# Expert weights loaded and split in 28 pieces inside the attention steps, and the first steps of a language-model tower rebuilt

## The chip, the core and the metric

The kernel runs on one core of a Trainium2 chip. The metric is device time in microseconds (us), the median of several executions; a separate, profiled execution gives the trace. Engines are named as in the profile: PE (matmul) and PEld (its weight load), DVE (vector), ACT (scalar), POOL (GpSimd), SP (which here only issues transfers).

## What is computed

For 64 sequences of 128 token ids (8192 tokens, width 192), in float32:

```python
x = turns[ids]                                    # 8 numbers a token
emb = einsum('bstp,tpd->bsd', x[..., None] ** arange(5), poly) + pos
h = (emb - mean) * rsqrt(var + 1e-12) * gamma + beta
# attention on layernorm(h): 12 heads of 16, two score maps, one V
out = (softmax(q1 k1) - lam * softmax(q2 k2)) @ v1
h = h + (out * rsqrt(mean(out**2) + 1e-6) * norm_w) @ W_proj + b_proj
# feed-forward on layernorm(h): top-1 of 4 experts, hidden 768
h = h + (gelu(xn @ W1[e] + b1[e]) @ W2[e] + b2[e])   # e = argmax(xn @ Wg + bg)
```

## The kernel before, in words

Tokens are taken in 32 groups of 256 (`NG`, two blocks of 128 each). The attention part is a software pipeline written out by hand: `over_steps` runs steps -4 to 36 on every engine, each step has 12 slots, and the plans (`PE_PLAN`, `ACT_PLAN`, `DVE_PLAN`, `POOL_PLAN`) give each task a slot and an offset, so that in step s a task of offset o works on group s + o. Every engine runs its own list in program order and waits on semaphores. A group passes through about nine steps:

- offset 4 and 3: POOL gathers the rows of `turns` (two indirect transfers, "gather", L587) and forms powers ("PW"); PE turns them (F1), ACT copies `powersT`, PE multiplies (F2); DVE adds positions (E1), takes statistics and e1 (E2); POOL takes a root ("R1", L503 and L505) and makes h0 and hb, the first residual, in three operations ("H0", L596, L602, L604).
- offset 2: POOL's `roots` (L517 to L525, at slot 0 of every step) turns the variances of three layernorms of three different groups into scales, by one power of six columns (L522), and nb; ACT applies them (`xh0` at slot 2, `xh1` at slot 4, L1017), POOL makes the low halves ("XL", L530 and L532), PE turns the result (F3), ACT copies `xT`, and PE makes Q and K (F4 to F6, L722) and V. Numbers are held as pairs of float16 (high and low), so ACT copies the high half (`qkh`) and DVE subtracts for the low (`qkl`, L1317). SP sends Q and K through memory (`qk_dram`) to restack the heads.
- offset 0 to -2: PE makes scores (S, L785), DVE takes negated maxima (L1191), these are turned (NM0, NM1), copied by ACT (`nmT`) and sent by SP into an extra row of Q (two transfers for each block, L429); PE makes scores again with the maximum in them (T, L798), ACT takes exponentials (`probs`, L945), PE multiplies with V (L825). In program order the T of slot 4 is followed by F2, the product of slot 4, and RK.
- offset -2 to -5: KO (turned products), division and difference on DVE (o1, o2, oo), another normalization, projection, second residual h1 (from hb, L1345), third layernorm (xn3), the choice of expert, the row number (`slot_i`, slot 6), and POOL's "scatter" of the finished row into `routed` (slot 7, L567).

After step 36 DVE forms a table of tiles (256 rows of one expert each), SP writes pads and loads tiles, and 35 tiles run through the chosen expert's weights (L863, L875), as pairs of float16.

In before, hb holds the residual of all 64 blocks. In step 32, slot 4, when 24 blocks of it are used up, ACT issues five transfers (`load_expert_weights`, L908 to L919): the empty row block, and all of W1 and W2 (5376 KB; W1's last 64 rows go in twice) into that part of hb. In steps 33 and 34 ACT makes the eight float16 high halves (`expert_weights` of ACT), in steps 34, 35 and after step 36 DVE makes the eight low halves (`expert_weights` of DVE, L1147 and L1151); W2's go where the K stacks were. The first tile's products wait for all eight (`ffn_set`).

Set-up of constants: SP loads what the first steps need, ACT issues 14 more loads in step -3 (`load_constants`), DVE prepares in `prepare`: the Q, K, V weights in step -2, the fill of one K stack (L1098) and its V columns in each of steps -2, -1 and 0, and everything else in one block at the head of step 1 (L1104 to L1138).

Of the kernel before, what the change touches and what calls it, by code (L numbers as in the profile page):

```python
# [12 lines left out]
P = 128  # L13
# [29 lines left out]
STAGE = EXPERTS * 2 * HIDDEN + EXPERTS * HIDDEN // P * D  # L43
# [21 lines left out]
             "gather": (2, 4), "H0": (8, 3), "PW": (10, 4), "X3L": (4, -4)}  # L65
# [14 lines left out]
FIRST, LAST = -4, NG + 4  # L80
UNROLL = 3
# [62 lines left out]

def upto(groups, per):

    return per * max(0, min(groups, NG))

# [13 lines left out]
def build(nc, x, turns, poly, pos_table, ln_gamma, ln_beta, w_qkv1, w_qkv2, w_proj, b_proj, norm_w,  # L162
          lambda_1, lambda_2, xpos, wg, bg, w1, b1, w2, b2, out):
    ctx = ExitStack()
    with ctx:
# [62 lines left out]
        hb = sb("hb", [P, NB, D], F32)  # L228
# [59 lines left out]

        stage = hb[:, 0:STAGE // D, :].rearrange("p n d -> p (n d)")
        W1N, W2N = EXPERTS * 2 * HIDDEN, EXPERTS * HT * D  # L290
        stage1 = stage[:, 0:W1N].rearrange("p (e r h) -> p e r h", e=EXPERTS, r=2)
        stage2 = stage[:, W1N:W1N + W2N].rearrange("p (e n) -> p e n", e=EXPERTS)
        w1f = sb("w1f", [P, EXPERTS * 4 * HIDDEN], F16)
        w2f = Ks_all[:, :].rearrange("p c t n -> p (c t n)")
        w1s = w1f[:, :].rearrange("p (e r x h) -> p e r x h", e=EXPERTS, r=2, x=2)
        w2s = w2f.rearrange("p (e x n) -> p e x n", e=EXPERTS, x=2)
# [39 lines left out]
        def apart(eng, sem_, value):  # L336

            if isinstance(value, int):
                ge(eng, sem_, value)
            else:  # L340
                eng.wait_ge(sem_, value).then_inc(S["waits_apart"], 1)

# [20 lines left out]
        def _(sp):  # L363
# [16 lines left out]
            def step(at):  # L380
# [21 lines left out]
                if at.active(1):  # L402
                    apart(sp, S["scr_w1"], v_scr)
                    apart(sp, S["scr_w2"], v_scr)
                    stack(c, 1, (0, 1, 0))

# [55 lines left out]
        def _(pool):  # L462
# [44 lines left out]
            def roots(at):  # L507

                n = at.const - FIRST + 1
# [7 lines left out]
                pool.tensor_scalar(var[:, 0:2, :], mvs[:, :, :, 1], 1.0, 1e-5, ALU.mult, ALU.add).then_inc(S["var_set"], 1)  # L517
                pool.tensor_scalar(nb2[:, 0, :], mvs[:, 0, :, 0], -1.0, 0.0, ALU.mult, ALU.add).then_inc(S["nb2_set"], 1)
                ge(pool, S["sq_set"], upto(at.const - 2, GB))
                pool.tensor_scalar(var[:, 2, :], sumsq[:, :], 1.0 / D, 1e-6, ALU.mult, ALU.add).then_inc(S["var_set"], 1)  # L520
                pool.wait_ge(S["var_set"], 2 * n)
                pool.tensor_tensor(rs[:, :, :], var[:, :, :], mhalf[:, :, :], ALU.pow).then_inc(S["rs_set"], 1)  # L522
                pool.wait_ge(S["nb2_set"], 2 * n - 1)
                pool.wait_ge(S["rs_set"], n)
                pool.tensor_tensor(nb2[:, 1, :], nb2[:, 0, :], rs[:, 0, :], ALU.mult).then_inc(S["nb2_set"], 1)  # L525

# [12 lines left out]
            def slot_step(at, slot):  # L539
# [18 lines left out]
                if slot == 0:  # L558
                    roots(at)
# [15 lines left out]
                if due("R1"):  # L575
# [3 lines left out]
                          S["rs1_set"], 1e-12)  # L579
                if due("gather"):  # L580

                    off = POOL_PLAN["gather"][1]
                    c = at.par(off)

                    ge(pool, S["pw_ready"], at.val(off, 1, -2))
                    for b in range(GB):
                        pool.indirect_dma_start(  # L587
                            out=turn[:, c, b, :], out_offset=None, in_=turns,
                            in_offset=bass.IndirectOffsetOnAxis(ap=ids[:, at.val(off, GB, b):at.val(off, GB, b) + 1], axis=0))\
                            .then_inc(turns_in[c], 16)  # L590
                if due("H0"):
# [12 lines left out]
                    pool.tensor_tensor(hb[:, bass.ds(at.val(off, GB, 0), GB), :], h0[:, :, :], mid(bproj[:, :], GB),  # L604
                                       ALU.add).then_inc(S["hb_set"], 1)
                if due("PW"):
# [10 lines left out]
                        .then_inc(S["pw_ready"], 1)  # L617
                if due("X3L"):
# [23 lines left out]
        def _(pe):  # L642
# [48 lines left out]
            def task(at, name):  # L691
# [51 lines left out]
                elif base_name(name) == "KP":  # L743
                    ge(pe, S["oT_set"], at.val(off, 1, 1))
# [24 lines left out]
            def step(at):  # L769
                if at.it is None and at.const == 1:  # L770
# [40 lines left out]
            def weighted(at, w, off):  # L811

                c, b = at.par(off), w // 2
                if w == 0:
                    if at.const + off == 0:
                        pe.wait_ge(S["setup_dve"], 1)
                    ge(pe, S["v_set"], at.val(off, 1, 1))
# [23 lines left out]
            def expert_step(at):  # L841
# [9 lines left out]
                if at.it is None and at.const == 0:  # L851

                    pe.wait_ge(S["ffn_set"], 2 * EXPERTS)
# [30 lines left out]
        def _(act):  # L884
# [23 lines left out]
            def load_expert_weights():  # L908

                act.wait_ge(S["h1_set"], STAGE // D)  # L910

                act.wait_ge(S["small_set"], 5)
                nc.scalar.dma_start(routed[EXPERTS * CAP:ROWS].rearrange("(p j) w -> p j w", j=2), row[3][:, :, :])\
                    .then_inc(S["pads_out"], 16)
                nc.scalar.dma_start(stage1[:, :, 0, :], w1[:, 0:P, :].rearrange("e p h -> p e h")).then_inc(S["ffn_in"], 16)
                for r in (0, TAIL):
                    nc.scalar.dma_start(stage1[r:r + TAIL, :, 1, :], w1[:, P:D, :].rearrange("e p h -> p e h"))\
                        .then_inc(S["ffn_in"], 16)
                nc.scalar.dma_start(stage2.rearrange("p e (k d) -> p e k d", d=D),  # L919
                             w2.rearrange("e (k p) d -> p e k d", p=P)).then_inc(S["ffn_in"], 16)  # L920

            def expert_weights(at, slot):

                e = {(NG + 1, 8): 0, (NG + 2, 5): 1, (NG + 2, 7): 2, (NG + 2, 9): 3}.get((at.const, slot))
                if at.it is None and e is not None:
# [540 lines left out]
```

## Time and profile before

| | |
|---|---|
| three runs | 965.77, 964.1, 964.22 us; median 964.22 |
| profiled execution, its own time | 966.11 us |
| its span in the trace | 964.4 us |
| step 0 begins (POOL L517) | 49.68 us |
| step 3 begins | 103.65 us |
| step 32 begins | 628.08 us |
| first expert product (L863) | 707.17 us |

The profiled execution is 1.7 us longer than its span, and 1.9 us longer than the median of the runs.

### The profile page before, as it was taken

The numbers are of one execution on the slowest core, as the hardware profiler recorded it, in microseconds if no ns is written. First come the engines' busy times: TensorE is split into PE (matmuls) and PEld (weight loads), VectorE is DVE, ScalarE is ACT, GpSimd is POOL, SyncE is SP. The second block draws the span as 40 slices with busy tenths as digits, with TensorE's granted clock in tenths as the row PEclk, the third lists the DMA queues.
The fourth block names the chain that finished last, engine by engine and source line by source line (L and its number), as shares of the span: only waits on it lengthen the run. The fifth ranks groups of instructions, "written<-read, shape, count | busy, mean of one in ns | idle before, by whom it ended". The sixth has DMA issues, their size and how long they took to land.

```text
span 964.4 us, 35148 instructions
## 1 busy us (share of the span) xinstructions
PE 811.9 (84%) x11931; PEld 635.0 (66%) x11932; DVE 748.8 (78%) x2085; ACT 629.9 (65%) x1409; POOL 578.3 (60%) x974
## 2 busy tenths in 40 slices
PE   1658899998999999999998999845179999999994
PEld 0446667776767777777776777633168787788884
DVE  1677899999999999999999999744556666666663
ACT  0336788888888888888888888756244444445451
POOL 7875777887787788788788775335502322323232
PEclk9968999999999999999999999886579999999998
DMA  3274556765665765665665665472232222323220
GB/s 82 63 123 103 116 102 142 145 119 133 147 127 125 141 140 121 147 139 124 132 140 113 143 150 129 101 194 91 111 98 82 92 85 77 99 75 97 80 80 6
DMA packets 157315, 108.82 MB, mean 113 GB/s; under 512 B 17652, under 2 KB 146790, under 8 KB 157174
## 3 DMA queue, kind: packets, MB, share of 16 engines
q1 hardware_dynamic: 141554, 79.94, 37.0%
q0 software_dynamic: 9504, 19.68, 7.5%
q10 hardware_dynamic: 6116, 7.36, 2.7%
q8 instruction: 84, 1.38, 0.7%
q14 instruction: 57, 0.47, 0.2%
HBM read 59.91 MB, written 47.20 MB: 111 GB/s over the span
## 4 chain that ended last, share of the span: by engine, by line
PE 47%; DVE 17%; issue 11%; DMA 8%; ACT 6%; POOL 6%; SPq 3%; ACTq 0%; DVEq 0%; POOLq 0%
PE s_bank L863 6%; PE t_bank L863 6%; PE misc L722 6%; DMA Qs_all<-nmT 6%; PE o_bank L875 6%; PE misc L875 6%; DVE nm L1191 5%; PE misc L678 3%; DVE qkl L1317 3%; PE o_bank L825 3%; PE misc L686 3%; PE s_bank L785 3%; PE misc L738 2%; PE t_bank L798 2%; DVE bst L1156 1%
## 5 line engine op out<-in xcount | busy, mean ns | idle before, releaser
L945 ACT ACTIVATE probs<-t_bank 128x512 f32<-128x512 f32 x384 | 227.8, 597 | 95.9 <-PE t_bank L798 90.9
L1191 DVE TENSOR_REDUCE nm<-s_bank 128x4 f16<-128x512 f32 x384 | 253.4, 677 | 30.4 <-PE s_bank L785 29.6
L632 POOL DMA_INDIRECT out_dram<-xn,tokens x70 | 72.8, 1041 | 187.3 <-DVE xn L1438 176.0
L722 PE MATMUL misc<-xT,wqkv 128*128 128x256 f16 x960 | 128.6, 284 | 22.0 <-DVE o L1292 15.5
L722 PEld LDWEIGHTS misc<-xT,wqkv 128*128 128x128 f16 x960 | 92.0, 101 | 45.4 <-DVE o L1292 18.1
L567 POOL DMA_INDIRECT routed<-row,slot_i x64 | 64.0, 1000 | 65.4 <-DVE slot_i L1310 53.1
L785 PE MATMUL s_bank<-Ks_all,Qs_all 48*128 48x128 f16 x1536 | 78.2, 222 | 20.7 <-DVE nm L1191 20.6
L798 PE MATMUL t_bank<-Qs_all,Ks_all 49*128 49x128 f16 x1536 | 76.8, 220 | 17.8 <-DMA Qs_all<-nmT 13.4
L1420 DVE CAST Qs_all<-probs 128x512 f16<-128x512 f32 x105 | 47.1, 449 | 49.2 <-ACT probs L1059 49.2
L886 ACT ACTIVATE xT<-misc 128x768 f16<-128x768 f16 x50 | 41.9, 838 | 66.4 <-PE misc L678 66.4
L785 PEld LDWEIGHTS s_bank<-Ks_all,Qs_all 48*128 48x128 f16 x1536 | 44.4, 95 | 54.0 <-DVE nm L1191 34.4
L738 PE MATMUL misc<-ident,ot 128*128 128x128 f32 x384 | 72.1, 298 | 6.8 <-ACT nmT L886 3.5
L1422 DVE TENSOR_TENSOR Qs_all<-probs,Qs_all 128x512 f16<-128x512 f32 x105 | 73.1, 696 | 3.6
L587 POOL DMA_INDIRECT turn<-in_L_tok_turns_dram,ids x64 | 65.7, 1026 | 17.1 <-issue 17.1
L1317 DVE TENSOR_TENSOR qkl<-misc,qkh 128x512 f16<-128x512 f32 x96 | 64.5, 672 | 7.2 <-ACT qkh L886 7.2
L886 ACT ACTIVATE oT<-misc 128x768 f16<-128x768 f16 x49 | 39.5, 807 | 43.7 <-PE misc L678 43.7
L886 ACT ACTIVATE qkh<-misc 128x512 f16<-128x512 f32 x96 | 56.6, 589 | 16.3 <-PE misc L722 16.3
L798 PEld LDWEIGHTS t_bank<-Qs_all,Ks_all 49*128 49x128 f16 x1536 | 51.3, 96 | 23.0 <-DMA Qs_all<-nmT 16.0
L886 ACT ACTIVATE ot<-o_bank 128x384 f32<-128x384 f32 x128 | 64.3, 502 | 1.4 <-PE o_bank L825 1.4
L738 PEld LDWEIGHTS misc<-ident,ot 128*128 128x128 f32 x384 | 40.8, 144 | 27.3 <-ACT nmT L886 9.3
L875 PE MATMUL o_bank<-Ks_all,Qs_all 128*128 x648 | 58.1, 247 | 0.0
L522 POOL TENSOR_TENSOR rs<-var,mhalf 128x6 f32<-128x6 f32 x41 | 55.8, 1361 | 3.4
(188 smaller groups left out, 1994.2 us busy)
## 6 DMA issues: line engine op xcount, KB each, us to landing
Qs_all<-qk_dram SPq DMA_DIRECT2D x192, 96.0 KB
Ks_all<-qk_dram SPq DMA_DIRECT2D x192, 96.0 KB
row<-routed SPq DMA_DIRECT2D x35, 400.0 KB, 3.2
qk_dram<-qkh SPq DMA_DIRECT2D x32, 256.0 KB
qk_dram<-qkl SPq DMA_DIRECT2D x32, 256.0 KB
qk_dram<-qkh SPq DMA_DIRECT2D x32, 128.0 KB, 1.9
qk_dram<-qkl SPq DMA_DIRECT2D x32, 128.0 KB, 2.2
hb<-in_L_ffn_W_dram ACTq DMA_DIRECT2D x1, 2304.0 KB, 22.2
```

The source lines that it names most:

```text
L632: pool.indirect_dma_start(out=out.rearrange("b s d -> (b s) d"), out_offset=bass.IndirectOffsetOnAxis(ap=tokens[:, c, j:j + 1], axis=0), i ...
L722: mm = pe.matmul(m[:, half * GT:half * GT + GT], wqkv[:, r, part, t * P:t * P + P], xT[:, k, :], start=i == 0, stop=i == len(TERMS) - 1)
L738: mm = pe.transpose(m[:, c * P:c * P + P], ot[w % 2][:, c * P:c * P + P], ident[:, :])
L785: mm = pe.matmul(s_bank[a][:, i * P:i * P + P], Qs[at.par(off)][rows, p, n], Ks[at.par(off)][rows, p, n], start=True, stop=True)
L798: mm = pe.matmul(t_bank[a][:, i * P:i * P + P], Ks[at.par(off)][rows, p, n], Qs[at.par(off)][rows, p, n], start=True, stop=True)
L863: mm = pe.matmul(bank_[:, (t - 2 * k) * GT:(t - 2 * k + 1) * GT], w1f[:, bass.ds(at_w, P)], xe[at.par(0, 2)][:, ck, :], start=i == 0, stop ...
L875: mm = pe.matmul(y_bank[c][:, j * D:j * D + D], hid[:, c, x, k, j * P:j * P + P], w2f[:, bass.ds(e_down * (2 * HT * D) + (w * HT + k) * D, ...
L886: nc.scalar.activation(dst, src, ACT.Copy).then_inc(done, 1)
L945: nc.scalar.activation(probs[k % PROBS][:, :], t_bank[k % 2][:, :], ACT.Exp, scale=SCALE)\
L1191: V.tensor_reduce(nm[at.par(off)][:, b, k % 2, 4 * (cc // 2):4 * (cc // 2) + 4], s_bank[k % 2][:, :].rearrange("n (i m) -> n i m", i=4), A ...
L1317: V.tensor_tensor(qkl[:, 2 * t:2 * t + 2, :].rearrange("p t n -> p (t n)"), misc[BANK_OF[f"F{4 + t}"]][:, :], qkh[:, 2 * t:2 * t + 2, :].r ...
L1422: V.tensor_tensor(hid[:, c, 1, 2 * k:2 * k + 2, :], g, hid[:, c, 0, 2 * k:2 * k + 2, :], ALU.subtract).then_inc(S["hl_set"], 1)
```

## The change

W1 and W2 are cut into 28 pieces of 128 x 384 float32 (192 KB, seven for each expert). Piece n belongs to step n + 3: SP issues its load at the end of step n + 2 into one of two stage buffers (one transfer, two for eight of the pieces), ACT copies the high half at the head of slot 9, and POOL subtracts for the low half in slot 11, after PW and ahead of the next step's VL (which multiplies V by lambda) and `roots`. hb becomes a ring of eight groups, W2's halves get a buffer of their own. SP waits for the subtraction of piece n - 2 before it loads piece n.

In the first steps: `roots` is left out in steps -4 and -3, and in steps -2 to 2 works on two of the six columns; the gather of group 0 is at the head of step -4 and all others are one step earlier (offset 5); H0 of groups 0 to 2 is done by DVE in three operations; ACT issues the 14 loads before its first step; the K fills and what needs no loaded data go to DVE's step -4; the rest of the block of step 1 is spread over steps 0 to 2 (`prepare_between`).

```diff
 POOL_PLAN = {"SO": (1, -3), "VL": (0, 0), "scatter": (7, -5), "XL": (5, 2), "R1": (7, 3),
-             "gather": (2, 4), "H0": (8, 3), "PW": (10, 4), "X3L": (4, -4)}
+             "gather": (2, 5), "H0": (8, 3), "PW": (10, 4), "X3L": (4, -4)}
+ROOTS, ALL_ROOTS = FIRST + 2, 3
+H0_DVE = 3
...
+            def load_piece(n):          
+                e, k = divmod(n, PIECES)
+                ge(sp, S["ffn_set"], n - 1)
+                to = stage[:, n % 2, :]
+                if k < 2:
+                    parts = [(to, w1[e, 0:P, PIECE * k:PIECE * k + PIECE])]
+                elif k < 4:
+                    cols = w1[e, P:D, PIECE * (k - 2):PIECE * (k - 2) + PIECE]
+                    parts = [(to[0:TAIL], cols), (to[TAIL:P], cols)]
+                else:
+                    rows = w2[e, 2 * P * (k - 4):2 * P * (k - 4) + 2 * P]
+                    parts = [(to.rearrange("p (k d) -> p k d", d=D), rows.rearrange("(k p) d -> p k d", p=P))]
+                for into, of in parts:
+                    sp.dma_start(into, of).then_inc(S["ffn_in"], 16)
...
             def roots(at):
...
+                every = at.const >= ALL_ROOTS
+                k = 2 if every else 1
+                pool.tensor_scalar(var[:, 0:k, :], mvs[:, 0:k, :, 1], 1.0, 1e-5, ALU.mult, ALU.add).then_inc(S["var_set"], 1)
...
+                if every:
+                    ge(pool, S["sq_set"], upto(at.const - 2, GB))
+                    pool.tensor_scalar(var[:, 2, :], sumsq[:, :], 1.0 / D, 1e-6, ALU.mult, ALU.add).then_inc(S["var_set"], 1)
+                n_ = 3 if every else 1
+                pool.tensor_tensor(rs[:, 0:n_, :], var[:, 0:n_, :], mhalf[:, 0:n_, :], ALU.pow).then_inc(S["rs_set"], 1)
...
-                if slot == 0:
+                if slot == 0 and at.const >= ROOTS:
                     roots(at)
...
+                if (at.const, slot) == (FIRST, 0):
+                    gather(0)
                 if due("gather"):
+                    gather(at.const + POOL_PLAN["gather"][1])
-                if due("H0"):
+                if due("H0") and at.const + POOL_PLAN["H0"][1] >= H0_DVE:
...
+                    ge(pool, S["h1_set"], upto(at.const + off - KEEP + 1, GB))
...
+                if slot == SLOTS - 1 and piece_of(at) is not None:
+                    n = piece_of(at)
+                    pool.wait_ge(S["w1h_set"], n + 1)
+                    pool.tensor_tensor(piece_into(n, 1), stage[:, n % 2, :], piece_into(n, 0), ALU.subtract)\
+                        .then_inc(S["ffn_set"], 1)
...
-            def load_expert_weights():
-            def expert_weights(at, slot):
...
+                    if slot == 9 and piece_of(at) is not None:
+                        n = piece_of(at)
+                        act.wait_ge(S["ffn_in"], pieces_in(n))
+                        copy(piece_into(n, 0), stage[:, n % 2, :], S["w1h_set"])
...
+            load_constants()
             over_steps(act, step)
...
+                if at.const == FIRST:
+                    for c in range(3):
+                        V.memset(Ks[c].rearrange("p t n -> p (t n)").bitcast(I32), ONES16).then_inc(S["ones_set"], 1)
...
-                if at.const == 1:
+            def prepare_between(at, slot):
...
-                    if (at.const, slot) == (NG + 2, 4):
-                        expert_weights(0, 1)
-                    if (at.const, slot) == (NG + 3, 4):
-                        expert_weights(2, 3)
...
+                if slot == 8 and 0 <= at.const + 3 < H0_DVE:
+                    for b, done in ((0, "gm_set"), (1, "h0_set")):
+                        V.scalar_tensor_tensor(out=h0[:, b, :], in0=e1[:, b, :], scalar=rs1[:, 1, b:b + 1],
+                                               in1=beta[:, :], op0=ALU.mult, op1=ALU.add).then_inc(S[done], 1)
...
-            expert_weights(4, 5, 6, 7)
             dve.wait_ge(S["table_set"], 2)
```

## Rows read from the trace of the kernel before

**Rows 1.** The page, part 1 (busy, share), and windows, one stretch
```profile
PE 811.9 (84%) x11931; PEld 635.0 (66%) x11932; DVE 748.8 (78%) x2085; ACT 629.9 (65%) x1409; POOL 578.3 (60%) x974
...
651.90:664.30 12.40, 11.64 (x144) 7.85 (x144) 3.76 (x17) 8.47 (x15) 4.28 (x6) 0.60 0.49 151
```

**Rows 2.** Timeline of POOL: L517, the start of steps 18, 19 and 28
```profile
379.04 0.20 POOL L517 TENSOR_SCALAR var<-mvs 128x4 f32<-128x4 f32 x1
...
397.17 0.19 POOL L517 TENSOR_SCALAR var<-mvs 128x4 f32<-128x4 f32 x1
...
562.19 0.19 POOL L517 TENSOR_SCALAR var<-mvs 128x4 f32<-128x4 f32 x1
```

**Rows 3.** Timeline of step 19, ACT, DVE, PE and POOL
```profile
399.72 0.55 ACT L1017 ACTIVATE xn<-h,nb,rs 128x192 f32<-128x192 f32 x1 [0.43 <-POOL nb L525]
...
400.61 0.57 ACT L945 ACTIVATE probs<-t_bank 128x512 f32<-128x512 f32 x1
...
401.33 0.36 DVE L1292 TENSOR_TENSOR o<-misc,rc 128x192 f32<-128x192 f32 x1
...
401.47 0.39 PE L798 MATMUL t_bank<-Qs_all,Ks_all 49*128 49x128 f16 x8
...
401.74 0.91 PE L708 MATMUL misc<-poly_sb,powersT 40*128 40x192 f32 x4
...
406.96 1.01 POOL L567 DMA_INDIRECT routed<-row,slot_i  x1 [1.51 <-DVE slot_i L1310]
```

**Rows 4.** Timeline of step 18, slots 8 to 10, DVE and PE
```profile
391.02 0.34 DVE L1292 TENSOR_TENSOR o<-misc,rc 128x192 f32<-128x192 f32 x1
...
391.41 1.27 PE L722 MATMUL misc<-xT,wqkv 128*128 128x256 f16 x10 [0.57 <-DVE o L1292]
...
393.04 0.69 DVE L1191 TENSOR_REDUCE nm<-s_bank 128x4 f16<-128x512 f32 x1 [0.38 <-PE s_bank L785]
```

**Rows 5.** Groups by form, POOL, steps 9-27: xcount | busy, mean ns | idle
```profile
L602 POOL TENSOR_TENSOR h<-e,beta 128x384 f32<-128x384 f32 x19 | 19.1, 1007 | 1.5
...
L532 POOL TENSOR_TENSOR xs<-xn,xs 128x256 f16<-128x256 f32 x19 | 12.6, 665 | 0.0
...
L530 POOL TENSOR_TENSOR xs<-xn,xs 128x128 f16<-128x128 f32 x19 | 8.5, 448 | 1.0 <-ACT xs L1017 1.0
```

**Rows 6.** Timeline of ACT in step 18
```profile
378.70 0.53 ACT L886 ACTIVATE os<-oo 128x384 f16<-128x384 f32 x1
...
393.27 0.60 ACT L945 ACTIVATE probs<-t_bank 128x512 f32<-128x512 f32 x1 [1.80 <-PE t_bank L798]
```

**Rows 7.** Timeline of the first steps, POOL, DVE and PE
```profile
4.33 0.20 POOL L517 TENSOR_SCALAR var<-mvs 128x4 f32<-128x4 f32 x1
...
7.50 1.22 POOL L587 DMA_INDIRECT turn<-in_L_tok_turns_dram,ids  x1 [0.64 <-issue]
...
36.83 1.34 DVE L1098 MEMSET Ks_all<- 128x1536 int32 x1 [0.27 <-issue]
...
69.37 0.34 PEld L785 LDWEIGHTS s_bank<-Ks_all,Qs_all 48*128 48x128 f16 x8 [5.59 <-DVE nm L1191]
```

**Rows 8.** Timeline of ACT in step 32
```profile
637.00 1.08 ACT L945 ACTIVATE probs<-t_bank 128x512 f32<-128x512 f32 x2 [2.70 <-issue]
```

**Rows 9.** The chain of work that ended last, steps 31 to the first tiles
```profile
625.69 3.65 DMA Qs_all<-nmT
...
643.88 7.99 DMA Qs_all<-nmT
...
669.61 2.16 POOL os L532
...
673.44 1.44 ACT w1f L886
...
684.40 2.74 POOL row L530
...
702.29 4.22 DMA row<-routed
```

More of the change, by code:

```diff
@@ L142, in over_tiles, with roots_at, vars_at, kept @@
         step(At(None, s, TILES, UNROLL_B))
+def roots_at(step):
+    return max(0, step - ROOTS + 1)
+def vars_at(step):
+    return roots_at(step) + max(0, step - ALL_ROOTS + 1)
 def upto(groups, per):
     return per * max(0, min(groups, NG))
+def kept(group):
+    return group % KEEP * GB
+def piece_of(at):
+    n = at.const - FIRST_PIECE
+    return n if 0 <= n < EXPERTS * PIECES else None
+def pieces_in(n):
+    e, k = divmod(n, PIECES)
+    return 16 * (e * (PIECES + 2) + k + 1 + max(0, min(k, 3) - 1))
 def head_of(k, i, depth):
@@ L525, in roots, with gather @@
                 pool.tensor_tensor(nb2[:, 1, :], nb2[:, 0, :], rs[:, 0, :], ALU.mult).then_inc(S["nb2_set"], 1)
+            def gather(g):
+                ge(pool, S["pw_ready"], g - 2)
+                for b in range(GB):
+                    pool.indirect_dma_start(
+                        out=turn[:, g % 3, b, :], out_offset=None, in_=turns,
+                        in_offset=bass.IndirectOffsetOnAxis(ap=ids[:, GB * g + b:GB * g + b + 1], axis=0))\
+                        .then_inc(turns_in[g % 3], 16)
             def low(dst, src, high_set, value, done):
@@ L769, in step @@
             def step(at):
-                if at.it is None and at.const == 1:
+                if at.const == 0:
                     pe.wait_ge(S["consts_in"], CONSTS * 16)
@@ L922, in expert_weights @@
-            def expert_weights(at, slot):
-                e = {(NG + 1, 8): 0, (NG + 2, 5): 1, (NG + 2, 7): 2, (NG + 2, 9): 3}.get((at.const, slot))
-                if at.it is None and e is not None:
-                    act.wait_ge(S["ffn_in"], 64)
-                    act.wait_ge(S["t_ready"], NCH * NG)
-                    copy(w1s[:, e, :, 0, :], stage1[:, e], S["w1h_set"])
-                    copy(w2s[:, e, 0, :], stage2[:, e], S["w2h_set"])
-                if at.it is None and at.const == LAST and slot == SLOTS - 1:
-                    nc.scalar.activation(sq[0:1, 0, 0:1], sumsq[0:1, 0:1], ACT.Gelu).then_inc(S["w2h_set"], 1)
@@ L934, in step @@
             def step(at):
                 for slot in range(SLOTS):
[L936 to L940 removed]
+                    if (at.const, slot) == (FIRST + 1, 4):
+                        act.wait_ge(S["small_set"], 5)
+                        nc.scalar.dma_start(routed[EXPERTS * CAP:ROWS].rearrange("(p j) w -> p j w", j=2), row[3][:, :, :])\
+                            .then_inc(S["pads_out"], 16)
```

148 lines of the change are left out of this document (68 added, 80 removed).

## The prediction

> **What bounds the kernel now.** I read the page first: no engine is full over the span (PE 84%, DVE 78%, POOL 60%) [rows 1], so the kernel has to be read by stages. The starts of the pipeline's steps (the timeline of POOL) give the stages: the table above has the starts of steps 0, 3 and 32 and the first expert product, and between 3 and 28 the steps follow each other evenly. An even step takes 18.13 us (379.04 to 397.17), and the mean over steps 19 to 27 is (562.19 - 397.17) / 9 = 18.34 [rows 2]; the 0.2 between them comes from a few steps that are about 1 us longer.
>
> Then I asked, in the timeline of one even step, which waits close a loop. There are two. One runs through DVE and PE: o2 of slot 8 ends at 391.36, PE's F4 starts 0.05 later and says that it waited for it, the scores behind F4 let DVE go on at 393.04, and from there to the next o2 DVE has no other wait worth naming [rows 4]. That loop has no slack. The other runs through POOL: ACT's xn waits 0.43 for nb, the last result of `roots`; behind xn and xs come the exponentials of slot 3, which end at 401.18; the second scores (T) need them, and behind T stand F2, the product and RK in PE's order; DVE's `slot_i` needs RK; POOL's scatter waits 1.51 for `slot_i`; and from the scatter on POOL works without a gap through R1, H0, PW and VL to the next `roots` [rows 3]. What is this loop's slack? F2 starts at 401.74, 0.05 after o2 ends at 401.69: it waits for DVE, not for T. T started at 401.47 without holding F2 up, and could have started some 0.1 after 401.18. So the loop through POOL has 0.2 us of slack and no more [rows 3]. POOL's 60% hides this: its only large wait, 1.51, stands before the scatter, where it helps nothing behind it.
>
> At both ends the kernel is bound by other things: by a serial chain through POOL, PE, ACT and DVE at the start, by transfers and ACT at the end [rows 7 to 9].
>
> **The first steps: 12 us less.** (1) The first gather is issued at 7.50, behind `roots` that began at 4.33 on variances that nobody reads; without them it comes some 2.5 earlier (3.17 less the 0.64 that the gather itself took to issue) [rows 7]. (2) Up to group 0's first projection I count 3.4 more: step -3 drops the same block of 2.5, of which I take 1.0, since R1 then waits for PE and DVE; H0 to h0 is two POOL operations, the second of 1.0 [rows 5], against two short DVE ones, 1.2; `roots` of step -2 on a third of the columns, 1.2. (3) In steps -1 and 0 the fills of 1.34 on DVE, which stand ahead of a qkl that PE waits for [rows 7], go to step -4, and `roots` stays short: 3.5 on DVE and POOL, of which PE's own order lets 2.3 through. (4) In step 1 the block of set-up keeps PE waiting for DVE for 5.59 [rows 7]. 0.7 of it stays at the head of the step, and ACT would wait for nb, about 1.1 of it: 3.8. Sum 2.5 + 3.4 + 2.3 + 3.8 = 12.0. Bounds: 9 if PE's order lets nothing of (3) through and 0.7 less of (4); 15 if it all comes through. The 14 loads on ACT cost nothing: ACT has no work before the first powers are turned. If they delay the gathers' data, (1) shrinks; that is inside the bounds. H0 on DVE, about 1.3 for each of three steps, is hidden: DVE waits for POOL and PE in those.
>
> **The pieces in steps 3 to 30: 14 us more.** The load: SP issues one or two transfers after the K stack, where it has only the next step's nmT behind it; costed at nothing in the forecast (but see the rivals). SP's wait for piece n - 2's subtraction is a step old by then, and ACT's for the load nearly a step. ACT's copy: 128x384 into float16 takes 0.53, and in slot 10, right behind it, ACT waits 1.80 for PE [rows 6]: nothing, and 0.5 a step if that cover went. POOL's subtraction: 128x128 takes 0.448 and 128x256 takes 0.665 in this form [rows 5], so 384 take 0.448 + 2 x 0.217 = 0.88; the upper bound is the 1.007 of 128x384 in float32 [rows 5]. I take 0.9. Its wait for ACT's copy is over by then, but behind it on POOL stand VL and `roots`, and xn waits for `roots` already. So 0.9 goes into the loop through POOL, 0.2 is slack: an even step becomes 18.13 + 0.7 = 18.83. Now DVE and PE have 0.7 to spare in every step and can make good most of the single late transfers, which cost 0.2 a step today: I give back 0.15. Net 0.55 a step. H0 of the last group is in step 28, so 26 steps (3 to 28) count: 26 x 0.55 = 14.3. Bounds: 0 if the subtraction is absorbed; 26 x 1.0 = 26 with the upper price and no slack. The even price lets me narrow this to 9 to 20 in the forecast's own case. The gathers' earlier step, the ring's wait for an h1 of two steps ago and PE's shifted waits for set-up cost nothing: each waits for work that has been done a step before.
>
> **The end: 14 us less.** Steps 32 to 36, in the order of the chain: ACT stands 2.70 in issuing the five transfers [rows 8]; the nmT transfer behind the load lands after 7.99 instead of the 3.65 of the step before, 4.3 [rows 9]; POOL's two-operand work takes 2.16 and 2.74 while DVE subtracts weights, against 0.665 and 0.448 for the same forms [rows 5, 9], 1.5 + 2.3; the copy gT waits behind ACT's w1f copy of 1.44 [rows 9], about 1.1. Together 11.9. Behind the stall PE's granted clock is 0.60 of full for 12.4 us in which PE is busy 11.64 [rows 1], so it paces that stretch; with the stall halved I take 2 of it. Sum 14, bounds 11 (less than half of gT and no clock) to 17 (and 3 for a third such operation on POOL). DVE's last four subtractions, after step 36, bring nothing: the first tiles wait for a transfer of 4.22 [rows 9] which lands after them.
>
> **Sum.** The profiled execution took 966.1 (span 964.4): 966.1 - 12.0 + 14.3 - 14 = 954.4. The median of the runs is 1.9 below the profiled one: **952.5**.
>
> **Rivals.** (A) The subtraction is absorbed: ACT's exponentials and T are less tight than I read, or POOL takes it faster. For it: POOL's idle 40% [rows 1]. Against it: the slack in [rows 3]. Then the steady part costs 0 to 4, and the time is 964.2 - 26 = 938, or 932 with the upper gains.
> (B) Slower: the piece's packets stand ahead of the next step's nmT transfer, which T of slot 6 needs, and hold it in every step. For it: under the load of all weights the same transfer took 7.99, not 3.65 [rows 9]; that is 4.3 for the bytes of 28 pieces issued at once. Against it: a piece is a 28th of that. It decides when the step grows by more than 1.07 us in all ((26 + 1.9) / 26); at 1.2 the time is 964.2 - 26 + 31 = 969.
> The Trainium skill (DMA: Bandwidth & Descriptors, "Rules for kernel authors") advises to coalesce many small transfers into a large one, and says that transfers of all issuing engines share the same 16 DMA engines and interleave. By that rule the pieces cost more DMA time than the four large loads, and it speaks for (B). The 7.99 agrees that transfers hold each other up; whether a single piece does, no row of before can show.
> (C) The start gives little: the constants' transfers delay the gathers, and what POOL saves is waited for elsewhere in the chain. With 4 of the 12: 960.5.
>
> **How the numbers follow.** The measurement tells 0.2%, 1.9 us, from no change. The forecast with its own range 944 to 961 gets 0.60; A (932 to 944) 0.17; B 0.11 (967 and up, and some at 962 to 966); C 0.12 (957 to 965). Faster (under 962.3): 0.58 of the forecast, 0.17 and 0.06, so 0.81; same 0.09; slower 0.10. For 8 in 10 the range has to take in the middle of A and most of C: 938 to 963.
>
> **What the profile after would show.** Right: `roots` begin 18.7 to 18.9 apart in the middle; ACT waits about 1 us for nb in each of these steps, PE's T of slot 4 waits for exponentials, and DVE gets waits of some 0.7 a step; step 0 begins at about 41 and step 3 about 12 earlier than before; no wait for a load in step 32, and no POOL operation of over 1.1 us but the power and the scatters in steps 33 to 36. Wrong: steps still of 18.1 to 18.3 (A); T waiting for the nmT transfer in most steps (B); step 3 beginning less than 5 earlier (C).

## The result, and the profile after

The changed kernel takes 957.17 us (median of 4 runs, 956.75 to 957.46) against 964.87 of the kernel before (964.1 to 965.77); the ratio is 0.9896, 95% interval 0.9865 to 0.9927 (the two medians by themselves stand at 0.992). The profiled execution took 957.46, its span is 955.7. That is faster by about 1%, with 952.5 forecast and 938 to 963 as the range. The sum came out 5 too low, while two of its parts were off by 5.7 and 4.7 in opposite directions: that it came so near is in part luck.

Timeline of POOL in the changed kernel: L573 is the first root of a step (L517 before), here of steps 0, 3, 19 and 20.

```profile
46.82 0.19 POOL L573 TENSOR_SCALAR var<-mvs 128x2 f32<-128x2 f32 x1 [0.69 <-issue]
...
97.35 0.19 POOL L573 TENSOR_SCALAR var<-mvs 128x4 f32<-128x4 f32 x1 [0.64 <-issue]
...
400.58 0.20 POOL L573 TENSOR_SCALAR var<-mvs 128x4 f32<-128x4 f32 x1
...
419.59 0.19 POOL L573 TENSOR_SCALAR var<-mvs 128x4 f32<-128x4 f32 x1
```

Read against the starts of before (the table, and [rows 2]), these starts split the 8.7 by which the span shrank:

| stretch | before | after | measured | forecast |
|---|---|---|---|---|
| start to step 3 | 103.65 | 97.35 | -6.3 | -12 |
| steps 3 to 31 | 524.43 | 539.56 | +15.1 | +14.3 |
| steps 32 to 35 | 62.35 | 43.64 | -18.7 | -14 |
| step 36 to the end | 273.97 | 275.15 | +1.2 | 0 |

**The steady steps.** Timeline of one step of the changed kernel on POOL, ACT, PE and DVE, from the subtraction (L683) to the scatter:

```profile
417.65 0.92 POOL L683 TENSOR_TENSOR w1f<-stage,w1f 128x384 f16<-128x384 f32 x1
...
421.90 0.20 POOL L583 TENSOR_TENSOR nb<-nb,rs 128x2 f32<-128x2 f32 x1
...
422.13 0.55 ACT L1067 ACTIVATE xn<-h,nb,rs 128x192 f32<-128x192 f32 x1 [1.16 <-POOL nb L583]
...
423.65 0.40 PE L867 MATMUL t_bank<-Qs_all,Ks_all 49*128 49x128 f16 x8 [0.59 <-ACT probs L995]
...
425.48 0.85 DVE L1276 TENSOR_TENSOR oo<-o 128x192 f32<-128x192 f32 x1
...
428.42 0.14 DVE L1351 TENSOR_REDUCE slot_i<-where 128x2 int32<-128x8 f32 x1
...
429.39 1.01 POOL L634 DMA_INDIRECT routed<-row,slot_i  x1 [1.51 <-DVE slot_i L1351]
431.00 0.51 ACT L955 ACTIVATE w1f<-stage 128x384 f16<-128x384 f32 x1
```

`xn` now waits 1.16 for nb where it waited 0.43 [rows 3], T of slot 4 waits 0.59 for exponentials where it waited for none, and POOL still stands 1.51 ahead of the scatter: the same loop, one subtraction longer. Every step of 6 to 26 takes 18.99 to 19.03, the even ones 18.12 before. No step stands out any more; before, four took 19.1 to 19.5, three of them behind a T that waited 1.2 to 1.3 for a late nmT transfer, so that its mean over steps 6 to 27 was 18.33, and the mean grew by 0.65. From `roots` to the scatter it is 9.80 (419.59 to 429.39), and was 9.79 [rows 2, 3]; from the scatter to the next `roots`, where the subtraction stands, it is 9.2, and was 8.3. The waits over the stretch 160:560, engine, line and releaser, total, times, longest:

```profile
POOL routed L634 <- DVE slot_i L1351: 31.8, 21, 1.5
ACT xn L1067 <- POOL nb L583: 22.9, 21, 1.2
...
PEld t_bank L867 <- ACT probs L995: 13.5, 21, 0.8
```

**The start.** POOL in the first steps of the changed kernel, and windows of 2 us (span, busy of PE, PEld, DVE, ACT and POOL, granted clock, DMA share, GB/s):

```profile
5.36 1.16 POOL L589 DMA_INDIRECT turn<-in_L_tok_turns_dram,ids  x1 [1.11 <-DVE ids L1123]
...
13.62 0.21 POOL L673 COPY powers<-turn 128x16 f32<-128x16 f32 x1 [3.33 <-DMA turn<-in_L_tok_turns_dram,ids]
```

```profile
8.00:10.00 2.00, 0.00 (x0) 0.00 (x0) 1.75 (x5) 0.76 (x1) 1.61 (x2) 1.00 1.02 301
10.00:12.00 2.00, 0.00 (x0) 0.00 (x0) 0.96 (x11) 0.53 (x1) 0.29 (x1) 1.00 1.20 209
12.00:14.00 2.00, 0.00 (x0) 0.00 (x0) 0.00 (x0) 0.00 (x0) 0.38 (x2) 1.00 0.83 204
```

In the kernel before, the first power:

```profile
12.79 0.21 POOL L612 COPY powers<-turn 128x16 f32<-128x16 f32 x1 [2.83 <-DMA turn<-in_L_tok_turns_dram,ids]
```

The first gather is issued 2.1 earlier than before (5.36 against 7.50 [rows 7]), but the first power starts at 13.62, and before it did at 12.79. The DMA engines are busy until about 14 us (shares above 1 are as the view prints them), where before their share was 0.40 in the window 10:12 and nothing in 12:14.

**The end.** Windows of steps 32 to 35 after, and of step 33 before:

```profile
636.91:651.03 14.12, 10.86 (x224) 7.91 (x226) 10.02 (x35) 11.14 (x26) 6.28 (x12) 1.00 0.09 32
651.03:662.51 11.48, 7.52 (x144) 5.43 (x138) 6.32 (x28) 7.53 (x17) 6.62 (x11) 1.00 0.11 38
662.51:673.40 10.89, 3.87 (x36) 3.17 (x36) 3.59 (x19) 3.01 (x6) 6.45 (x12) 0.59 0.10 39
673.40:680.55 7.15, 1.45 (x20) 1.11 (x20) 1.62 (x11) 2.10 (x3) 5.35 (x9) 0.50 0.08 30
```

```profile
645.87:666.37 20.50, 11.64 (x144) 7.85 (x144) 6.03 (x29) 10.34 (x19) 6.41 (x12) 0.67 0.61 161
```

These steps took 17.79, 20.50, 14.51 and 9.55 before. In the first two the granted clock is now full (2.4 GHz), where it was 0.90 and 0.67 of it, with the same work on PE in fewer us. Step 32 is not always this short: in the profiled executions of the eleven kernels run here that end as the changed one does, it took 13.78 to 16.38, the longest at a granted clock of 0.69, while step 33 took 11.48 or 11.49 in all of them. So the 18.7 of this pair is 16.5 to 19.1 over the eleven. In the chain of waits of the changed kernel the operations of POOL that took 2.16 and 2.74 [rows 9] have shrunk to parts of these sizes, and no nmT transfer of over 4 us is left:

```profile
634.50 3.73 DMA Qs_all<-nmT
...
665.75 0.33 POOL os L599
...
676.92 0.43 POOL row L597
```

### The profile page after: what moved, and what is told of

Same layout as the page of the kernel before. It is cut to its first block, busy times and chain, and to the rows that moved or that the text cites. A ratio compares the mean times of both kernels' runs of the same rounds, so it can differ in the third digit from the quotient of the medians.

```text
span 955.7 us, 35225 instructions
## 1 busy us (share of the span) xinstructions
PE 812.1 (85%) x11931; PEld 633.3 (66%) x11932; DVE 760.8 (80%) x2086; ACT 629.2 (66%) x1429; POOL 581.4 (61%) x978
## 4 chain that ended last, share of the span: by engine, by line
PE 42%; DVE 29%; issue 12%; DMA 5%; POOL 5%; ACT 4%; SPq 2%; DVEq 1%; POOLq 0%; ACTq 0%
DVE nm L1232 9%; PE s_bank L932 6%; PE t_bank L932 6%; PE o_bank L944 6%; PE misc L944 6%; PE misc L789 6%; DVE qkl L1358 4%; PE misc L753 3%; DVE bst L1200 3%; DVE xn L1209 2%; PE misc L745 2%; DMA Qs_all<-nmT 2%; PE s_bank L854 2%; PE misc L805 2%; DVE oo L1276 2%
## 5 line engine op out<-in xcount | busy, mean ns | idle before, releaser
L789 PEld LDWEIGHTS misc<-xT,wqkv 128*128 128x128 f16 x960 | 92.7, 102 | 44.6 <-DVE o L1333 18.1
L867 PE MATMUL t_bank<-Qs_all,Ks_all 49*128 49x128 f16 x1536 | 76.5, 219 | 18.7 <-ACT probs L995 13.2
L1474 DVE CAST Qs_all<-probs 128x512 f16<-128x512 f32 x105 | 46.8, 446 | 56.2 <-ACT probs L1110 56.1
L589 POOL DMA_INDIRECT turn<-in_L_tok_turns_dram,ids x64 | 65.7, 1027 | 17.8 <-issue 16.2
L867 PEld LDWEIGHTS t_bank<-Qs_all,Ks_all 49*128 49x128 f16 x1536 | 50.1, 95 | 29.6 <-ACT probs L995 18.1
L944 PE MATMUL o_bank<-w2f,Qs_all 128*128 x648 | 58.1, 247 | 0.0
L1110 ACT ACTIVATE probs<-s_bank,b1T 128x256 f32<-128x256 f32 x106 | 44.5, 471 | 18.4 <-PE s_bank L932 17.6
```

The costliest lines, as they stand in the source:

```text
L789: mm = pe.matmul(m[:, half * GT:half * GT + GT], wqkv[:, r, part, t * P:t * P + P], xT[:, k, :], start=i == 0, stop=i == len(TERMS) - 1)
L867: mm = pe.matmul(t_bank[a][:, i * P:i * P + P], Ks[at.par(off)][rows, p, n], Qs[at.par(off)][rows, p, n], start=True, stop=True)
L944: mm = pe.matmul(y_bank[c][:, j * D:j * D + D], hid[:, c, x, k, j * P:j * P + P], w2f[:, bass.ds(e_down * (2 * HT * D) + (w * HT + k) * D, ...
```

## Experiments

Times are medians; the ratio to the kernel before, run on the same chip, is what is compared (0.9896 for the changed kernel; as its interval is 0.3% either way, a difference of two ratios is uncertain by 3 to 4 us).

Theory 1: the steps are 19.0 because POOL's subtraction stands in the loop scatter, R1, H0, PW, VL, roots, nb, `xn`, T, F2, RK, slot_i, scatter; its rivals are a piece's load on SP's queue, (B) of the prediction, and ACT's copy. Theory 2: the start gave less because the loads of the constants stand ahead of the first gathers in the DMA engines; its rival is that DVE's fills, which now run beside the gathers, hold up POOL's issuing of them. For the end, the question is which of the prediction's terms was too small.

**The subtraction ahead of the scatter.** The same instruction, in slot 6 of the next step, where POOL has its 1.51 of waiting:

```diff
+                if slot == 6 and piece_of(at.before()) is not None:
+                    n = piece_of(at.before())
...
                 if due("scatter"):
...
-                if slot == SLOTS - 1 and piece_of(at) is not None:
```

> The POOL subtraction of a piece is moved from slot 11 (between the sum PW and VL and the roots) to slot 6 of the next step, right ahead of the scatter, where POOL stands 1.51 us waiting for DVE's slot_i in the profile of the changed kernel. Theory 1 (the 0.92 us of the subtraction lie in the loop scatter, R1, H0, PW, VL, roots, nb, xn, T, F2, RK, slot_i, scatter, which has no slack): the even step falls from 19.01 back to 18.1 to 18.3, ACT's wait for nb of about 1 us goes, and the time is 957 - 26 x 0.8 = about 936 (932 to 941). Rival (the DMA of the pieces, or ACT's copy, sets the longer step): steps stay at 18.8 to 19.0 and the time at 953 to 958. A third, that the subtraction there holds DVE's operations with two SBUF operands up and so delays slot_i: steps of 18.5 to 18.8, 943 to 952.

957.26 us, ratio 0.9911 (0.9882 to 0.994): no gain, and steps of 18.99. Theory 1 as it stood is refuted, at least in what it said of the place. POOL and DVE around the scatter in this kernel:

```profile
406.04 0.67 POOL L599 TENSOR_TENSOR xs<-xn,xs 128x256 f16<-128x256 f32 x1
406.68 0.91 POOL L631 TENSOR_TENSOR w1f<-stage,w1f 128x384 f16<-128x384 f32 x1
409.10 1.01 POOL L640 DMA_INDIRECT routed<-row,slot_i  x1 [1.51 <-DVE slot_i L1351]
```

```profile
406.30 1.32 DVE L1308 COPY row<-token_no 128x2 int32<-128x2 int32 x1
407.53 0.68 DVE L1232 TENSOR_REDUCE nm<-s_bank 128x4 f16<-128x512 f32 x1
408.13 0.14 DVE L1351 TENSOR_REDUCE slot_i<-where 128x2 int32<-128x8 f32 x1
```

The subtraction sits in POOL's wait, and the wait behind it is as long as before. DVE's copy of two token numbers, which took 0.37 on average before the change, takes 1.32 here: it begins at 406.30 and ends at 407.62, and POOL's subtraction ends at 407.59. Behind it in DVE's order stand a maximum and slot_i, for which the scatter waits. So the 0.9 had gone out of POOL's queue and had come back into the same loop through DVE. The third expectation had named DVE as the engine that is held, but other operations of it, and had put the loss too low.

**The same, with the copy written as a reduction.** Nothing but the form of that DVE instruction differs from the run before:

```diff
-                    V.tensor_copy(row[at.par(off)][:, :, IDW:IDW + 1].bitcast(I32),
-                                  token_no[:, bass.ds(at.val(off, GB, 0), GB)].unsqueeze(2)).then_inc(S["id_set"], 1)
+                    V.tensor_reduce(row[at.par(off)][:, :, IDW:IDW + 1].bitcast(I32),
+                                    token_no[:, bass.ds(at.val(off, GB, 0), GB)].unsqueeze(2),
+                                    AX.X, ALU.max).then_inc(S["id_set"], 1)
```

> As the run with the early subtraction, and DVE's copy of the token numbers into row (128x2 int32, right ahead of slot_i) is written as a reduction over an axis of one element, same place, same result. In the run with the early subtraction this copy took 1.1 us on average, 0.37 before the change, and ended with POOL's subtraction; slot_i and with it the scatter came as much later as the subtraction had been taken out of the loop. Theory 1b (the subtraction holds the copy, and by it slot_i, in the loop through POOL): the reduction isn't held, takes under 0.3, the even step falls to 18.1 to 18.3 and the time is 957 - 26 x 0.8 = 936 (931 to 941). Rival (the step of 19.0 is set by the pieces' transfers or ACT's copy, and the long copy is only filling a wait): steps stay at 18.9 to 19.0, time 954 to 958. By the Trainium skill (SBUF - State Buffer, Who interferes with whom) a copy can take the port pair that DVE shares with GpSimd and a tensor_reduce never contends on this chip; that speaks for theory 1b.

941.87 us (937.21 to 946.92), ratio 0.9753 (0.9725 to 0.9782): 1.4% below the changed kernel. Its POOL and DVE at the same place, and the start of two steps:

```profile
414.07 0.90 POOL L631 TENSOR_TENSOR w1f<-stage,w1f 128x384 f16<-128x384 f32 x1
415.32 1.01 POOL L640 DMA_INDIRECT routed<-row,slot_i  x1 [0.35 <-issue]
```

```profile
413.69 0.14 DVE L1308 TENSOR_REDUCE row<-token_no 128x2 int32<-128x2 int32 x1
413.75 0.68 DVE L1232 TENSOR_REDUCE nm<-s_bank 128x4 f16<-128x512 f32 x1
414.35 0.15 DVE L1352 TENSOR_REDUCE slot_i<-where 128x2 int32<-128x8 f32 x1
```

```profile
388.02 0.19 POOL L573 TENSOR_SCALAR var<-mvs 128x4 f32<-128x4 f32 x1
...
405.83 0.19 POOL L573 TENSOR_SCALAR var<-mvs 128x4 f32<-128x4 f32 x1
```

The reduction takes 0.14 beside the running POOL operations, POOL's wait ahead of the scatter has shrunk to 0.35, and even steps take 17.81 to 18.0. Theory 1b holds: the subtraction costs what it puts into the loop through POOL, on POOL or on DVE. A part of the gain is the reduction's own: an even step of 17.81 is 0.3 less than before the change, where the copy took 0.37. The reduction with the subtraction left in slot 11 was not run; by the copy's 0.44 in the changed kernel against 0.14, an estimate, it would bring some 0.3 of the 1.2 that a step fell. The Trainium skill (SBUF — State Buffer, Who interferes with whom) says that VectorE's copy can take the ports that it shares with GpSimd, so that one of the two stands until the other's instruction ends, and that a reduction never does. The two runs agree, with 1.1 and 0.14 us on average for the same 256 numbers.

The time is 6 above the 936 that was expected: steps of 18.5 to 20.3 stand between those of 17.8, and the mean over steps 6 to 27 is 18.23. In the profiled execution five of them, of 18.5 to 19.0, follow a T that waited 0.4 to 1.1 for a late nmT transfer. The longest, step 25 with 20.31, has another cause:

```profile
502.59 2.67 DVE L1276 TENSOR_TENSOR oo<-o 128x192 f32<-128x192 f32 x1
...
504.14 0.90 POOL L631 TENSOR_TENSOR w1f<-stage,w1f 128x384 f16<-128x384 f32 x1
```

`oo` takes 0.50 in the step of the rows above. Here it lasts through four POOL operations without a gap, the last of them the subtraction, and the scatter then waits 2.98 for slot_i. So the early subtraction can still hold DVE, through `oo` instead of the copy.

**The subtraction twice.** A second one into a scratch tile in front of it, in the changed kernel's place.

```diff
+                    pool.tensor_tensor(spare[:, :], stage[:, n % 2, :], piece_into(n, 0), ALU.subtract).then_inc(S["spare_set"], 1)
                     pool.tensor_tensor(piece_into(n, 1), stage[:, n % 2, :], piece_into(n, 0), ALU.subtract)\
```

> POOL subtracts each piece twice at the same place (the first time into a scratch tile). Theory 1: each step of 3 to 28 grows by the whole 0.92, since no slack is left: even steps of 19.9, 957 + 26 x 0.92 = 981 (977 to 985). Rival (something else, DMA or ACT's copy, sets the 19.01 and the subtraction hides behind it): under 965.

980.56 us, ratio 1.0164 (1.0125 to 1.0203): 23.4 more than the changed kernel's median (25.9 by the ratios). That 26 x 0.917 is 23.8 is a coincidence in part, as the steps show. POOL's groups by form, 402:553 (count, busy, mean ns, idle), and windows of steps 19 and 20 (fields as above):

```profile
L684 POOL TENSOR_TENSOR spare<-stage,w1f 128x384 f16<-128x384 f32 x5 | 4.6, 917 | 0.0
L685 POOL TENSOR_TENSOR w1f<-stage,w1f 128x384 f16<-128x384 f32 x5 | 4.6, 915 | 0.0
```

```profile
411.59:431.67 20.08, 18.05 (x301) 13.95 (x296) 18.01 (x54) 16.25 (x37) 16.76 (x28) 0.92 0.52 127
431.67:451.16 19.49, 16.91 (x302) 13.04 (x296) 17.98 (x54) 15.82 (x37) 16.78 (x28) 1.00 0.75 139
```

Ten of the steps 6 to 26 run at the full granted clock and take 19.47 to 19.50, 0.48 more than in the changed kernel. The other eleven have a granted clock of 0.91 or 0.92 and take 20.0 to 20.6. In step 19 PE stood 1.17 waiting for exponentials, up to 415.77, and from about 417.6 to 421 the clock was the lower of its two levels, 1.2 GHz. So the second subtraction costs about half of its time in the loop, and the steps at the lower clock bring the rest. Why only half shows in step 20:

```profile
436.93 0.35 DVE L1278 TENSOR_TENSOR oo<-o 128x192 f32<-128x192 f32 x1
437.93 0.17 DVE L1301 TENSOR_TENSOR where<-misc,taken 128x8 f32<-128x8 f32 x1 [0.66 <-PE misc L837]
441.09 1.01 POOL L635 DMA_INDIRECT routed<-row,slot_i  x1 [0.90 <-DVE slot_i L1353]
```

From the scatter to the next `roots` it is now 10.07 (441.09 to 451.16), 0.87 more. But from `roots` to the scatter it is 9.42 and no longer 9.80: `oo` takes 0.35, not 0.85, and DVE waits for RK (L837) instead of being late for it.

**ACT's copy twice, and the load twice.** These double the other two parts of a piece, each into a scratch tile.

```diff
+                        copy(spare[:, :], stage[:, n % 2, :], S["spare_set"])
                         copy(piece_into(n, 0), stage[:, n % 2, :], S["w1h_set"])
```

> ACT copies every piece twice at the same place (the first time into a scratch tile): 0.5 us more for ACT in steps 3 to 30. Theory (ACT's copy is covered by its wait for PE in slot 10, of 1.5 us): nothing, 955 to 959. Rival (ACT's copy is part of what makes the step 19.0): 957 + 26 x 0.5 = 970 (964 to 971).

956.04 us, ratio 0.9897 (0.9878 to 0.9916): nothing; the cover in slot 10 holds for 0.5 more.

```diff
+                sp.dma_start(spare[:, n % 2, :], w1[e, 0:P, 0:PIECE]).then_inc(S["spare_in"], 16)
```

> SP issues a second load of 128x384 float32 behind that of the piece, into a scratch tile, in each of steps 2 to 29: the pieces' DMA load doubled. Theory 1 (the loads are hidden): 955 to 960. Rival (the pieces' packets hold the next nmT transfer or the K stack): at least 0.3 us a step more, 965 or above, with waits of PE for DMA in most steps.

955.23 us, ratio 0.9887 (0.9869 to 0.9906): nothing, steps of 18.97 to 19.04. Rival (B) is refuted with twice the bytes of a piece: the load costs nothing that shows.

**The constants' loads back in step -3.**

```diff
                     if (at.const, slot) == (FIRST + 1, 4):
+                        load_constants()
...
-            load_constants()
             over_steps(act, step)
```

> The loads of the constants go back from the start of ACT's work to slot 4 of step -3, with nothing else changed. Theory 2 (the constants' packets stand ahead of those of the first gathers, whose data the first power waits 3.33 us for): the first power begins at about 10.5 to 11.5 instead of 13.62, step 0 about 2 earlier, and the time is 954.5 to 955.5 if nothing in steps -3 to -1 then waits for the constants. Rival (DVE's fills of K beside the descriptor writing of the gathers make them late): first power at 13.4 to 13.8, time 956.5 to 958.

954.49 us, ratio 0.9886 (0.9854 to 0.9917). The total is too near the changed kernel's to tell alone; the timeline tells:

```profile
4.47 1.16 POOL L589 DMA_INDIRECT turn<-in_L_tok_turns_dram,ids  x1 [0.17 <-issue]
...
11.87 0.21 POOL L673 COPY powers<-turn 128x16 f32<-128x16 f32 x1 [2.47 <-DMA turn<-in_L_tok_turns_dram,ids]
```

The ids come 0.9 earlier, the first power 1.75 earlier (13.2 to 14.0 in the kernels with the constants first), and step 0 starts at 43.4 instead of 44.3 to 46.8.

**DVE's fills back in steps -2 to 0.** The rival cause for the late gathers.

```diff
-                    for c in range(3):
-                        V.memset(Ks[c].rearrange("p t n -> p (t n)").bitcast(I32), ONES16).then_inc(S["ones_set"], 1)
...
+                if FIRST + 2 <= at.const < FIRST + 5:
+                    c = at.const - FIRST - 2
+                    V.memset(Ks[c].rearrange("p t n -> p (t n)").bitcast(I32), ONES16).then_inc(S["ones_set"], 1)
```

> The fills of K, Vx and Vl go back from the head of DVE's work to steps -2, -1 and 0, one chunk each, as before the change. Theory 2 (constants delay the gathers): the first gather's data come no earlier (first power at 13.4 to 13.8) and steps -1 and 0 get the fills back in DVE's order: step 0 begins 1 to 3 later, time 958 to 960. Rival (the fills hold up the gathers' descriptors): first power at 11 to 12, and the start gains about 2 of which the later fills take 1 to 2 back: 955 to 957.5.

956.91 us, ratio 0.9912 (0.9884 to 0.994); the first power starts at 13.74. The rival is refuted. Nor did the fills cost anything in their old place that shows in the time; step 0 starts at 45.5.

**The gathers ahead of the projection weights as well.** As the run with the constants late, and one wait on SP:

```diff
+            sp.wait_ge(turns_in[0], 32)
             for rows, src, r in ((slice(0, P), slice(0, P), 0), (slice(0, TAIL)
...
```

> As the run with the constants late, and SP issues the loads of the projection weights (wst) only when the first two gathers have landed. Theory 2b (whatever stands in the DMA engines ahead of the gathers delays them): the first power begins at 9.5 to 10.5 instead of 11.87, step 0 some 1.5 earlier, 952.5 to 954 if the weights still come before the first projection needs them. Rival (the gathers take 5 to 6 us from issue to landing by themselves): first power at 11.5 to 12, time 954 to 955.5, or more if the weights now come late.

952.74 us (950.13 to 955.06), ratio 0.985 (0.982 to 0.9879): 4.4 below the changed kernel by the ratios. The first power waits for nothing:

```profile
8.40 0.95 POOL L590 DMA_INDIRECT turn<-in_L_tok_turns_dram,ids  x1 [0.30 <-issue]
9.35 0.22 POOL L674 COPY powers<-turn 128x16 f32<-128x16 f32 x1
...
```

It starts 4.3 earlier than in the changed kernel, and step 3 starts at 90.5, 13.2 before its place in the kernel before. Theory 2b holds: of the 4.3, the constants' loads have 1.75 and those of the projection weights 2.5, at the least, since POOL is busy with gathers until the first power starts.

**The set-up block back in step 1.** All that was spread over steps 0 to 2 in one block at the head of step 1:

```diff
-                if (at.const, slot) == (0, 2):
+                if at.const == 1:
...
-                    prepare_between(at, slot)
```

> The changed kernel with the set-up operations that were spread over steps 0 to 2 put back in one block at the head of step 1. By the prediction's term (4): 957 + 3.8 = 961. By the two traces' step 1 (20.99 before, 17.96 after): 960. If the start's later steps absorb it: 957 to 958.

959.53 us, ratio 0.9915 (0.9891 to 0.994): 1.8 more by the ratios, 2.4 by the medians, about half of the term's 3.8; the intervals of the two ratios overlap. Step 1 takes 19.96 instead of the 15.6 to 18.1 of the other kernels.

**The large loads back in step 32.** They go to an unused DRAM buffer, since SBUF has no room for them; the pieces stay. Then, in a second kernel, also the eight copies on ACT and four subtractions on DVE at their old places, on scratch tiles.

```diff
+                    if (at.const, slot) == (NG, 4):
+                        nc.scalar.dma_start(old1[:, :, 0, :], w1[:, 0:P, :].rearrange("e p h -> p e h")).then_inc(S["spare_in"], 16)
...
+                        nc.scalar.dma_start(old2, w2.rearrange("e (k p) d -> p e k d", p=P)).then_inc(S["spare_in"], 16)
```

> The changed kernel, and in step 32 ACT issues again the four large loads of all expert weights, in the place that they had before the change, here from DRAM to an unused DRAM buffer with the same pieces. This puts back what the prediction priced at 2.7 (ACT's issuing) and 4.3 (the nmT transfer behind them): 957 + 7 = 964 (962 to 966). If a later wait in the tail absorbs part: 958 to 961. If the loads' collisions cost more than was priced: over 966.

966.07 us (962.13 to 971.25), ratio 0.9999 (0.9982 to 1.0016): the loads alone take back the whole gain, 10 by the ratios (8.9 by the medians). Windows of steps 32 and 33 in the profiled execution, the shortest of the runs (962.13):

```profile
634.10:651.10 17.00, 11.68 (x218) 8.82 (x218) 10.03 (x36) 11.46 (x26) 6.21 (x11) 0.90 0.61 208
651.10:667.40 16.30, 9.00 (x144) 6.30 (x144) 5.96 (x29) 7.70 (x17) 6.27 (x11) 0.90 0.56 177
```

They are 2.9 and 4.8 longer than without the loads, steps 34 and 35 the same. That is 7.7 here; the 4.8 of step 33 is clear, the 2.9 is about what step 32 varies by without the loads.

```diff
+                        copy(high[:, :], src[:, :], S["spare_2"])
+                        copy(high[:, 0:HT * D], src[:, 0:HT * D], S["spare_2"])
...
+                        V.tensor_tensor(rest[:, 0:HT * D], src[:, 0:HT * D], w2s[:, e, 0, :], ALU.subtract).then_inc(S["spare_3"], 1)
```

> As the run with the large loads, and ACT's eight copies in steps 33 and 34 and DVE's first four subtractions in steps 34 and 35 are put back as well, in their old places, on scratch tiles. By the prediction's terms (2.7 + 4.3 + 1.5 + 2.3 + 1.1 + 2 for the clock = 14): 971. By the step starts of the two traces (18.7 saved in steps 32 to 36): 975 to 976. If the single terms don't add, because what stands first absorbs the rest: 964 to 968.

974.06 us (969.45 to 979.11), ratio 1.0077 (1.005 to 1.0104): 17.5 more than the changed kernel by the ratios, 16.1 more in these four steps of the profiled execution. The copies and subtractions add 7.5 to the loads by the ratios, and most of it lies in steps 34 and 35:

```profile
668.50:683.20 14.70, 3.87 (x36) 3.17 (x36) 7.23 (x22) 10.50 (x12) 9.09 (x12) 0.54 0.08 29
683.20:693.20 10.00, 1.45 (x20) 1.10 (x20) 5.81 (x16) 2.81 (x4) 7.49 (x10) 0.50 0.06 21
```

**The two remedies together.** The early subtraction, the reduction and the constants back in step -3:

> As the run before with the reduction, and the constants' loads back in step -3. Theories 1b and 2 together: 936 - 2.5 = 933.5 (929 to 939). If the two are not independent (steps 3 to 6 absorb what the start gains): 936. If theory 1b falls: 953 to 956.

937.99 us (934.07 to 945.0), ratio 0.9708 (0.9676 to 0.974): the fastest version that was run. The projection weights behind the gathers weren't tried with it.

## Why the prediction was right in the sum and off in its terms

**The pieces: right in mechanism, near in size.** The subtraction was put at 0.9 and took 0.917. It does stand in the loop through POOL: from the scatter to `roots` the loop grew by 0.87, and with the reduction the step fell to 17.81 when it was taken out. The step grew by 0.88 and not by 0.7. Either the 0.2 of slack that [rows 3] seemed to leave was none, or it went into DVE's operations, `oo` of slot 5 above all: it stands ahead of slot_i in DVE's order, and takes 0.85 in the timeline above, beside POOL's work on `row`, where its group took 0.56 on average before. The kernel with two subtractions speaks for the second: there `oo` takes 0.35, and the way from `roots` to the scatter is 0.4 shorter. So the prediction's loop had slack, and the longer operations of DVE, which it left out, used it up. The give-back was 0.2 a step and not 0.15, since the late transfers are absorbed altogether. So 14.3 was forecast, and 15.1 measured; that these are so near is in part luck, as 0.65 a step in 22 steps (6 to 27) and 0.8 in the seven around them make it up, not 0.55 in 26. Load and copy cost nothing, as forecast; both doublings show it. The 0.7 of waits that DVE was to get did not appear: on average its `oo` takes 0.75 instead of 0.56 and its `xn` 0.67 instead of 0.45, two of each a step. That is 0.83 of longer operations in the place of waits.

**The start: step (1) failed.** "The 14 loads on ACT cost nothing" was priced by ACT's own idle time and not by the DMA engines that the loads share with the gathers; instead of 2.5 gained, the first power came 0.8 later. The prediction let this shrink (1) "inside the bounds" of 9 to 15. It went outside them: 6.3 in the profiled pair (6.3 to 8.9 with a mean of 7.6 over the profiles of the eight kernels run here that have this start). With the gathers' way free it was 13.2, near the 12. What (2) and (3) promised from the first power on, 5.7, came: from first power to step 0 it is 31 to 31.5 in the two kernels with earlier gathers, against 36.9 before, and not over 31.8 in the other kernels run here. Only in the changed kernel's own profile it is 33.2, a gain of 3.7; its step -1 took 14.49, and 12.8 in most of the others, and why is open. Inside (3) the fills were worth nothing that the time shows. Term (4) was put at 3.8: steps 0 to 2 are 3.4 shorter, and putting the block back costs 1.8 to 2.4. So the 6.3 is -0.8, 3.7 and 3.4. Of (C) the first half, that the constants delay the gathers, was right, with a smaller part of the start lost than it assumed; its second half, that POOL's savings are waited for elsewhere, is not what these stretches show.

**The end: the terms add, and their sum was too small.** The loads (2.7 + 4.3 = 7.0 forecast) cost 7.7 in one profiled execution and 9 to 10 over the runs. What the copies and subtractions added to that, POOL's and ACT's share with the clock (1.5 + 2.3 + 1.1 + 2 = 6.9), measured 7.5. Each is uncertain by 3 to 4, so that the loads' term was the one too small is likely, not shown. The upper bound of 17 did not hold the 18.7, nor most of the other ten kernels with this end. Of the 18.7, 2.6 came back in neither kernel; that is as much as step 32 varies by, DVE's four last subtractions and the fifth transfer weren't put back, and the loads went to DRAM, so what these 2.6 are stays open. So do the 1.2 lost behind step 36.

**The rivals.** (A) needed a place where the subtraction is absorbed. There is one, but not where the change put it, and not with DVE's copy as it is; with both mended the time is 942, near the 938 given for it. (B) fell.

The errors of the parts offset each other. The miss of 5 us, then, is 5.7 from the start, 0.8 from the pieces and 1.2 behind step 36, less 4.7 from the end, which makes 3.0 between the profiled executions; the other 1.6 come in because that of the changed kernel lay 0.3 above its median and that of before 1.9 above.

## What to carry to other kernels

An instruction moved into another queue's wait is free only if it holds no other engine there: look which short operations of the neighbour lie beside it, and whether one of them stands in the same loop. A transfer that costs its issuing engine nothing can still hold up another: here it moved the first power by 4.3, while a doubled load in the steady steps cost nothing; in the first microseconds of a kernel, order the loads by who waits first. When a doubled operation costs just its own time, look at the steps before calling it proof: here half came with a lower clock. A loop that sets an even step hides single late transfers, and they reappear when the loop gets shorter.

## What was unexpected of the hardware

A DVE copy of 128x2 int32 from SBUF to SBUF, of 0.37 us on average before, took 1.1 on average beside the subtraction, and in the step shown it lasted through two POOL operations in a row: it began at 406.30 during the one that ended at 406.71, and ended with the next. In a step of the run with the reduction an `oo` of 128x192 with two inputs, 0.50 in the step shown of that run, lasted 2.67 through four of them. The copy's numbers written as a reduction over one element took 0.14. Two rows of DVE's `tensor_reduce` of 128x512 out of PSUM beside the same POOL operations kept their 0.67 to 0.68.

The fills of 128x1536 int32 on DVE beside four gathers that POOL issued made no difference to the gathers (first power at 13.62 with them, 13.74 without), while loads of other queues moved it by 4.3.
